# Loading the first slab of the down projection in four pieces with a wait for each

### Which function is being tuned?

```
xn = layernorm(x)
s  = xn + gate * circ_corr(decayed_causal_sum(circ_conv(xn, bind_key)), unbind_key)
h  = silu(xn @ Wg.T / 127) * (xn @ Wu.T / 127)      # hidden width 3072
g  = silu(h @ Wd.T / 127)                           # back to width 1024
out = x + s * g
```

### What was edited?

For the first slab alone (`tg == 0`), each of the two loads is issued as two of half the size (12 of 24 blocks), every one with a semaphore of its own. The first output block of that slab waits for each quarter just before the first matmul that reads it. Slabs 1 to 3 are loaded and waited for as before.

```diff
+    HHALF = HT // 2
+    h3f_q = {}
     for tg in range(NTG):
         if tg >= 2:
             wait("sync", "e_t", dn_done.get((tg - 1) * NT - 1, 0))
-        op("sync", f"q_h3{tg % 2}", 16, lambda e, tg=tg: e.dma_start(
-            out=hh3[tg % 2][:, :, :], in_=hh_v[:, :, tg * TGS:(tg + 1) * TGS]))
-        in3b_q[tg] = op("sync", f"q_h3{tg % 2}", 16, lambda e, tg=tg: e.dma_start(
-            out=hl3[tg % 2][:, :, :], in_=hl_v[:, :, tg * TGS:(tg + 1) * TGS]))
+        if tg == 0:
+            for fi, (buf, vw, k0) in enumerate(
+                    ((hh3, hh_v, 0), (hh3, hh_v, HHALF),
+                     (hl3, hl_v, 0), (hl3, hl_v, HHALF))):
+                h3f_q[fi] = op("sync", f"q_h3f{fi}", 16,
+                               lambda e, buf=buf, vw=vw, k0=k0: e.dma_start(
+                    out=buf[0][:, k0:k0 + HHALF, :],
+                    in_=vw[:, k0:k0 + HHALF, 0:TGS]))
+            in3b_q[0] = 0
+        else:
+            ...
@@ in the loop over the output blocks n
-            wait("tensor", f"q_h3{tg % 2}", in3b_q[tg])
+            if tg == 0 and u == 0:
+                wait("tensor", "q_h3f0", h3f_q[0])
+            elif tg > 0:
+                wait("tensor", f"q_h3{tg % 2}", in3b_q[tg])
             wait("tensor", "e_s", g_done.get(u - 4, 0))
             nmm = 0
             for src in (hh3, hl3):
                 for k in range(HT):
                     nmm += 1
+                    if tg == 0 and u == 0:
+                        if src is hh3 and k == HHALF:
+                            wait("tensor", "q_h3f1", h3f_q[1])
+                        elif src is hl3 and k == 0:
+                            wait("tensor", "q_h3f2", h3f_q[2])
+                        elif src is hl3 and k == HHALF:
+                            wait("tensor", "q_h3f3", h3f_q[3])
```

More of the change, by code:

```diff
@@ L150, in build_nc @@
                  + [f"q_h3{i}" for i in range(2)]
+                 + [f"q_h3f{i}" for i in range(4)]
                  + [f"q_sx{i}" for i in range(2)]
@@ L667, in build_nc @@
             wait("sync", "e_t", dn_done.get((tg - 1) * NT - 1, 0))
-        op("sync", f"q_h3{tg % 2}", 16, lambda e, tg=tg: e.dma_start(
-            out=hh3[tg % 2][:, :, :], in_=hh_v[:, :, tg * TGS:(tg + 1) * TGS]))
-        in3b_q[tg] = op("sync", f"q_h3{tg % 2}", 16, lambda e, tg=tg: e.dma_start(
-            out=hl3[tg % 2][:, :, :], in_=hl_v[:, :, tg * TGS:(tg + 1) * TGS]))
+        if tg == 0:
[8 more added lines that the diff above has]
+        else:
+            op("sync", f"q_h3{tg % 2}", 16, lambda e, tg=tg: e.dma_start(
+                out=hh3[tg % 2][:, :, :], in_=hh_v[:, :, tg * TGS:(tg + 1) * TGS]))
+            in3b_q[tg] = op("sync", f"q_h3{tg % 2}", 16, lambda e, tg=tg: e.dma_start(
+                out=hl3[tg % 2][:, :, :], in_=hl_v[:, :, tg * TGS:(tg + 1) * TGS]))
         for n in range(NT):
```

### What did one profiled run look like?

The page is one execution under the profiler, slowest core; times in us unless marked ns, Lnnn a source line. Parts: engine busy times, 40 slices in busy tenths (PEclk is TensorE's granted clock), DMA queues, the critical chain, the costliest instruction groups (busy, mean ns, idle before and its releaser), DMA issues.

```text
span 1610.2 us, 15546 instructions; the slowest of 8 cores (1591.7 to 1610.2 us)
## 1 busy us (share of the span) xinstructions
PE 1311.8 (81%) x5684; PEld 605.8 (38%) x5792; DVE 395.0 (25%) x746; ACT 229.7 (14%) x356; POOL 55.7 (3%) x108
## 2 busy tenths in 40 slices
PE   0897401179888089999999999999996499999998
PEld 0443201134334034444444444444442144444443
DVE  1554516653222012211222211222211011111111
ACT  1322213310000011111111111111111000000000
POOL 0000100000000300000000000000000001111110
PEclk9998755589999589999999999999998699999999
DMA  9111496664443994112111211111113925546221
GB/s 286 55 40 52 90 161 180 170 140 136 142 133 86 196 194 96 37 40 92 40 40 35 90 40 39 40 40 34 39 40 76 300 76 136 178 116 198 79 72 60
DMA packets 170330, 164.67 MB, mean 102 GB/s; under 512 B 74384, under 2 KB 148240, under 8 KB 170256
## 3 DMA queue, kind: packets, MB, share of 16 engines
q1 hardware_dynamic: 55952, 69.28, 14.4%
q10 hardware_dynamic: 103424, 58.74, 12.1%
q0 software_dynamic: 10880, 35.66, 11.7%
HBM read 123.80 MB, written 58.72 MB: 113 GB/s over the span
## 4 chain that ended last, share of the span: by engine, by line
PE 77%; DMA 8%; ACTq 5%; DVE 3%; issue 3%; ACT 1%; SPq 1%; DVEq 0%
PE pp L594 21%; PE pp L607 20%; PE pp L690 10%; PE pb L690 10%; PE pb L427 7%; ACTq L390 5%; PE pb L521 5%; PE pp L521 3%; DMA xn3l<-xnl_scr 3%; DMA hl<-hl_scr 2%; DMA ho2l<-hol_scr 2%; DMA xbuf<-xw 1%; DVE stg_hol L378 1%; SPq L196 1%; ACT stg_hoh L476 1%
## 5 line engine op out<-in xcount | busy, mean ns | idle before, releaser
L594 PE MATMUL pp<-xn3h,wgb 128*128 128x512 bf16 x752 | 181.4, 381 | 51.3 <-DMA xn3l<-xnl_scr 50.4
L622 DVE SCALAR_TENSOR_TENSOR h_st<-pp,sg_st 128x512 f32<-128x512 f32 x96 | 66.4, 692 | 499.4 <-PE pp L607 499.4
L407 PE MATMUL pp<-identf,xnbuf 128*128 128x128 f32 x160 | 34.3, 386 | 185.8 <-DVE stg_hol L378 141.4
L594 PE MATMUL pp<-xn3l,wgb 128*128 128x512 bf16 x754 | 180.0, 379 | 0.7
L607 PE MATMUL pp<-xn3l,wub 128*128 128x512 bf16 x753 | 180.0, 379 | 0.8
L607 PE MATMUL pp<-xn3h,wub 128*128 128x512 bf16 x752 | 179.9, 379 | 0.8
L594 PEld LDWEIGHTS pp<-xn3h,wgb 128*128 128x128 bf16 x768 | 75.4, 98 | 142.2 <-issue 52.6
L690 PE MATMUL pp<-hh,wdb 128*128 128x512 bf16 x374 | 86.9, 386 | 37.8 <-DMA hl<-hl_scr 37.2
L427 PE MATMUL pb<-corrtb,convb 128*128 128x512 f32 x256 | 114.8, 607 | 0.0
L627 ACT CAST hh_st<-h_st 128x512 bf16<-128x512 f32 x96 | 59.3, 617 | 354.8 <-DVE h_st L622 354.8
L594 PEld LDWEIGHTS pp<-xn3l,wgb 128*128 128x128 bf16 x768 | 75.2, 98 | 90.8 <-issue 0.3
(11 more groups left out here) (92 smaller groups left out, 797.7 us busy)
## 6 DMA issues: line engine op xcount, KB each, us to landing
hh_scr<-hh_st ACTq DMA_DIRECT2D x96, 128.0 KB, 1.8
hl_scr<-hl_st ACTq DMA_DIRECT2D x96, 128.0 KB, 2.0
hh<-hh_scr SPq DMA_DIRECT2D x4, 3072.0 KB, 19.5
hl<-hl_scr SPq DMA_DIRECT2D x4, 3072.0 KB, 29.4
xbuf<-xw SPq DMA_DIRECT2D x20, 512.0 KB, 4.3
s_scr<-s_stage ACTq DMA_DIRECT2D x32, 256.0 KB, 3.9
s_in<-s_scr POOLq DMA_DIRECT2D x32, 256.0 KB, 4.2
x_in<-xT POOLq DMA_DIRECT2D x32, 256.0 KB, 4.5
```

The costliest lines, as they stand in the source:

```text
L407: fn = lambda e, c=c, k=k, bank=bank, sl=sl: e.transpose(out=pt[bank][:, sl * 128:(sl + 1) * 128], in_=xnbuf[c % 3][:, k * 128:(k + 1) * 1 ...
L594: st=(nmm == 1), sp=(nmm == 16): e.matmul(out=pt[bA][:, 0:512], lhsT=wgb[:, k, m * 128:(m + 1) * 128], rhs=src[tg % 2][:, k, :], start=st, ...
L622: h32_done[u] = op("vector", "e_v", 1, lambda e, u=u, bB=bB: e.scalar_tensor_tensor(out=h32_st[u % 2][:, 0:512], in0=pt[bB][:, 0:512], sca ...
```

### How long did it take before?

| | |
|---|---|
| time, median of 3 | 1613.35 us |
| the profiled execution's own time | 1611.81 us |
| its span (core 6, the slowest; the others 1591.7 to 1608.7) | 1610.2 us |
| TensorE busy with matmuls | 1311.8 us, 81% |
| VectorE, ScalarE, GpSimd busy | 395.0, 229.7, 55.7 us |
| mean granted TensorE clock, core 6 | 0.918 |
| the one wait of TensorE for `hl<-hl_scr` ahead of L690 | 37.2 us |
| `hh<-hh_scr`, 4 transfers of 3072 KB, issue to landing | median 19.5 us |
| `hl<-hl_scr`, 4 transfers of 3072 KB, issue to landing | median 29.4 us |

### Faster or slower?

New time over old: 0.9952, so close to no change.

The kernel with the change took 1606.17 us (median of 42 runs; lowest 1599.26) beside 1611.7 us (42 runs; lowest 1608.82). The ratio is 0.9952 with a 95% interval of 0.993 to 0.9973, that is 7.7 us less (4.4 to 11.3 us, from 1611.7 x (1 - ratio)).

The account below looks back on a forecast made before the run. TensorE, idle until the first slab is in and then fed without a gap, bounds the kernel: its first block ends at 1274.0 to 1276.7 instead of about 1284.1 us, gaining 7.4 to 10.1 us, hence 1604 us, range 1598 to 1611.

Parts of the forecast that it names:

- The last quarter lands where the low half did: At the handover: no bytes removed, DMA engines 89 to 98% busy, so the first slab's last quarter lands near 1271 us.
- Twelve matmuls are left then, 2.6 to 5.3 us: First block, after 1271.4 us: 12 matmuls remain, 5.3 us at 0.44 us each or 2.6 us at full clock's 0.22.
- The first quarter is in by 1247 to 1251 us: First slab's load: the first quarter, 1.57 MB, lands by about 1247 to 1251 us; the next needs six to seven us.
- TensorE keeps up: First block: 12 matmuls at the lower clock take 5.3 us, less than the six to seven the next quarter needs.
- The clock: TensorE in the first block: 0.44 us per matmul at the lower clock (0.50 granted), 0.22 us at the full clock.
- Quarters served in turn give 14 us: First slab's load: if quarters were served strictly in turn, the last would come near 1265 us, gain near 14 us.
- The time: Whole kernel: 1604 us forecast, range 1598 to 1611; chance 0.98 of staying within 2%.

### Why was the prediction right, and where its steps missed?

"Handover" here is, on one core, the time from the start of VectorE's last product of the gate and up stage to the start of ScalarE's first silu of the down projection. A quarter is one of the four loads of the first slab, 1.57 MB. Times at the handover are means of the 8 cores in one profiled execution, unless a core is named.

The main cause: the first output block's matmuls are no longer all behind the last byte. Before, the 48 matmuls of that block began when the whole slab was in, and ScalarE could take their result 13.0 us later. Now 36 of them are done by then, and the result is there 4.1 us after the last quarter's matmuls begin. As the load ends at the same time as before (TensorE's last wait ends 33.3 us after the gate/up stage's last product, 32.8 us before), the handover fell from 45.9 to 37.5 us. The 326 us behind it did not change, so the 8.4 us reach the end of each core. The timed ratio of 0.9952 is 7.7 us.

That it is this overlap, and not smaller transfers, was shown from both sides. With the four transfers but one wait for all, the handover was 44.8 us. With two whole transfers and a wait for each, it was 40.1 us: the separate waits on the high and the low half alone give 5.8 of the 8.4 us, and the cut into quarters the last 2.6. Timed on one chip, the mean span of a die was 1602.5 us before the change, 1602.4 us with the four transfers and one wait, and 1596.9 us with the two transfers and two waits.

Point by point:

- *The last quarter lands where the low half did.* Right: 30.6 us after the first issue, 31.2 us before. The forecast's reason, full DMA engines shared with the second slab, was right too: with the second slab held back, the matmuls on the last quarter started 2.2 us sooner.
- *Twelve matmuls are left then, 2.6 to 5.3 us.* Right. They took 4.19 to 5.28 us on six cores and 2.75 us on two.
- *The first quarter is in by 1247 to 1251 us, 6 to 10 us after its issue, and each next one six to seven us behind.* This step failed on the slowest core, where the first landed 14.7 us after its issue; the next ones followed 4.8, 5.0 and 6.0 us behind. On four of the eight cores the first landed after 9.3 to 9.6 us, inside the forecast. The forecast divided the quarter's bytes by the rate of the DMA engines as if nothing else were under way. But GpSimd's loads of `s_in` and `x_in`, four of 256 KB, had been issued up to 3 us earlier: in the first 5 us after the first quarter's issue they moved 0.79 MB on the slowest core and the slab's queue 0.12 MB. By the landing the slab's queue had moved 2.77 MB, more than one quarter, so part of the second had also gone ahead of the end of the first. With each quarter issued only after the one before it was in, the first quarter's matmuls began at 14.3 to 17.2 us on all cores, where four had begun at 20.0 to 20.9 us; the other four gained nothing. So transfers under way at once, the core's own or its neighbour's, explain one group's delay. GpSimd's loads account for much of what a lone first quarter took: with them it needed 8.7 to 11.2 us, and the two quarters after it, without them, 6.4 to 8.4 us. No run held these loads back.
- *TensorE keeps up.* Its reason missed: at the lower clock 12 matmuls took 5.1 us, a little more than the 4.8 us to the second quarter. It was right where it mattered: even a first quarter that late left 12 matmuls for the end, as TensorE began on the last two quarters 9.9 and 15.9 us after it began on the first. The missed steps cost nothing in the sum.
- *The clock.* The forecast left both levels open for the last 12 and did not say what would decide. TensorE had won back the full clock, 1.00 granted, during the first 24 matmuls on the slowest core, and after its idle gaps of 2.2 and 3.3 us it was at 0.53 again. With the gaps filled by matmuls that nobody reads, all eight cores ran the last 12 in 2.75 us, and the silu followed 1.3 us sooner. So what TensorE does in the gaps bears on the clock; the length of a gap alone does not settle it, as one core ran the last 12 at full clock after a gap of 2.72 us (second slab held back) and another at the lower clock after 2.70 us (the change alone).
- *Quarters served in turn give 14 us.* They did land one after another, but the last at 30.6 us after the first issue on the slowest core and not at 24: the first alone took 14.7 us, and the second slab's transfers share the rate at the end. With the second slab held back the handover fell by 11.9 us, not 14. Issuing each quarter only after the one before it was in did worse: the last quarter's matmuls began at 38.9 us instead of 33.3, with DMA engines 65 to 78% busy, and the handover was 43.7 us.
- *The time.* 1604 us was forecast, 9.4 us under the 1613.35 us known then, and 1606.17 us measured, within 1598 to 1611. The forecast gain of 7.4 to 10.1 us holds the 8.4 us of the traces and the 7.7 us of the ratio.

### What carries over to other kernels?

Where an engine stands idle for a load that it consumes in order, a semaphore for each part lets all but the last part's work vanish behind the transfer. The gain is bounded by that work (here 13 us, of which 8.4 came) and not by the wait (37 us), which stays as long as the bytes take. Once the work is hidden, look at what else the DMA engines carry (the second slab, not needed for 70 us, delayed the last quarter by 2.2 us; GpSimd's early loads moved 0.79 MB in the 5 us in which the first quarter's queue moved 0.12 MB) and at what the gaps do to TensorE's clock.

### What did the runs show of the hardware that was not expected?

The two groups of cores follow a pattern. Take the cores in pairs 0/1, 2/3, 4/5, 6/7: in the kernel before, in the kernel after and in its variants with two whole transfers, with one wait, with the second slab held back and with the gaps filled, the core of a pair whose gate and up stage ended later, each counted from its own first instruction, had the longer wait to its first matmul of the down projection, in 24 of 24 pairs. In the kernel after, TensorE began its first matmul of the down projection 20.0 to 20.9 us after VectorE's last product on the later cores, and 15.0 to 15.8 us after it on the earlier ones. In the first 5 us after the first issue the slab's queue moved 0.09 to 0.27 MB on the later cores and 0.44 to 0.71 MB on the earlier ones. The windows of the earlier core of a pair, core 3 of the kernel after (its first issue is at 1235.05 us):

```profile
1240.00:1245.00 5.00, 0.49 (x2) 0.25 (x3) 0.00 (x0) 0.00 (x0) 0.00 (x0) 0.50 1.09 357
1245.00:1250.00 5.00, 5.00 (x13) 1.65 (x12) 0.00 (x0) 0.00 (x0) 0.00 (x0) 0.50 1.09 348
1250.00:1255.00 5.00, 3.72 (x17) 1.54 (x16) 0.00 (x0) 0.00 (x0) 0.00 (x0) 0.96 1.02 300
1255.00:1260.00 5.00, 2.30 (x12) 0.90 (x10) 0.00 (x0) 0.00 (x0) 0.00 (x0) 1.00 1.00 289
```

It moves 348 to 357 GB/s from 1240 to 1250 us and 289 to 300 GB/s after that. Its neighbour, core 2, moved 265 to 310 GB/s from 1246 us on, by its own clock. In the kernel before, the earlier core 1 likewise went from 355 to 304 GB/s. The traces show the pattern and the rates. That the two cores of a pair take bandwidth from each other is an inference: no run with one core of a pair idle was made, and the profile does not line up the clocks of two cores. The Trainium skill, in "HBM Reference", section "Specifications (TRN2)", says that the two cores of a domain share its bandwidth, and gives about 358 GB/s for each when both stream. The sharing would fit this pattern, which no run here isolates. The rate was lower here: 265 to 310 GB/s on core 2 from 1246 us on, and the measurement decides for this kernel.
